# Decay differences of four heads as one 15-row bf16 matmul on rows laid out by DMA, and exp(a) broadcast by DMA

## The edit

`seg` becomes one matmul with 15 rows of contraction: for a group of four heads, 12 rows hold the three parts of the four a[t] against a 0/1 pattern, and 3 rows of -1 stand against the parts of a[l] of all four heads side by side in 512 columns, so that PSUM holds a[t] - a[l], and ScalarE's scale of -1 goes. The rows are put in place by DMA: GpSimd splits a into three parts (now in slot 18, and not in the tail), the parts go to DRAM, and 24 loads a stage bring them into `segl` and `segr` (one row set at each of four partition bases, filled once with -1 and the pattern). exp(a) goes to DRAM too, and 8 loads a stage lay it out over the channels in `e_sb`, now for the whole stage; the broadcast matmuls, ScalarE's copy, GpSimd's split of exp(a) and the negated copy of a go. The core of the diff:

```diff
 DECAY_SLOT = {True: 15, False: 14}
+SPLIT_SLOT = 18
 STAT_SLOT = {True: 8, False: 24}
...
+def row_group(g):
+
+    return 32 * (2 * (g // 4) + g % 2), g // 2 % 2
+
+
 def w_groups():
...
         causal = sb("causal", [P, P])
-        sel = sb("sel", [R3, HEADS], BF16)
-        selq = sb("selq", [R3, INTER], BF16)
+        own = sb("own", [P, 5 * REP - 3])
+        segl = sb("segl", [P, 2, ST], BF16)
         ones = sb("ones", [P, P])
...
         gm = sb("gm", [P, NQ, P])
-        e_sb = sb("e_sb", [P, XB, P])
+        segr = sb("segr", [P, NQ, 2, 4 * P], BF16)
+        e_sb = sb("e_sb", [P, XB, ST])
         xpad = sb("xpad", [P, 2, HEADS, 2 * HDIM])
...
+        a_dram = [nc.dram_tensor(f"a_parts{s}", [R3 * ST], BF16, kind="Internal").ap() for s in range(NST)]
+        e_dram = [nc.dram_tensor(f"e_rows{s}", [HEADS * ST], F32, kind="Internal").ap() for s in range(NST)]
         w_dram = [nc.dram_tensor(f"spline_w{i}", [P * WROW], F32, kind="Internal").ap() for i in range(3)]
...
+            def spread(s):
+
+                sp.wait_ge(sm["parts_ready"], s + 1)
+                sp.dma_start(a_dram[s].rearrange("(p t) -> p t", p=R3), a3[:]).then_inc(sm["st_parts"], 16)
+                sp.wait_ge(sm["exp_acum"], s + 1)
+                sp.dma_start(e_dram[s].rearrange("(p t) -> p t", p=HEADS),
+                             dl[0:HEADS, :]).then_inc(sm["st_exp"], 16)
+                sp.wait_ge(sm["st_parts"], 16 * (s + 1))
+                sp.wait_ge(sm["st_exp"], 16 * (s + 1))
+
+                if s:
+                    sp.wait_ge(sm["y_off"], NQ * s)
+                for n in range(8):
+                    rows = bass.AP(e_dram[s].tensor, n * ST, [[0, HDIM], [8 * ST, XB], [1, ST]])
+                    sp.dma_start(e_sb[HDIM * n:HDIM * n + HDIM, :, :], rows).then_inc(sm["ld_e"], 16)
+
+                if s:
+                    sp.wait_ge(sm["seg_psum"], 32 * s)
+                else:
+                    sp.wait_ge(sm["pattern"], 2)
+                for n in range(4):
+                    base, h0 = 32 * n, 16 * (n // 2) + n % 2
+                    for c in range(REP):
+                        row = HEADS * c + h0
+                        tall = bass.AP(a_dram[s].tensor, row * ST, [[2 * ST, 4], [8 * ST, 2], [1, ST]])
+                        sp.dma_start(segl[base + 4 * c:base + 4 * c + 4, :, :], tall).then_inc(sm["ld_rows"], 16)
+                        flat = bass.AP(a_dram[s].tensor, row * ST, [[P, NQ], [2 * ST, 8], [1, P]])
+                        m = base + 4 * REP + c
+                        sp.dma_start(segr[m:m + 1, :, :, :].rearrange("p q f (j l) -> p q (f j) l", j=4),
+                                     flat).then_inc(sm["ld_rows"], 16)
+
             load_x(1)
+            spread(0)
             for s in range(1, NST - 1):
                 load_x(s + 1)
+                spread(s)
                 store(s - 1)
                 load_res(s)
+            spread(NST - 1)
             store(NST - 2)
...
                 if k == 0:
-                    pe.wait_ge(sm["a3_ready"], r + 1)
+                    pe.wait_ge(sm["ld_rows"], 16 * N_SEG * (r + 1))
...
                     pe.wait_ge(sm["seg_read"], 32 * r + k - 1)
-                c = cols(q)
-                heads = sel[:, 8 * (g // 2) + g % 2:8 * (g // 2) + 8:2]
-                nc.tensor.matmul(bank[:, :].rearrange("p (h l) -> p h l", h=4), a3n[:, c], rep(heads, P),
-                                 start=True, stop=False, skip_group_check=True)
-                for j in range(4):
-                    h = head(g, j)
-                    last = nc.tensor.matmul(bank[:, j * P:(j + 1) * P], sel[:, h:h + 1].broadcast_to([R3, P]),
-                                            a3[:, c], start=False, stop=True, skip_group_check=True)
+                base, f = row_group(g)
+                last = nc.tensor.matmul(bank[:, :], segl[base:base + 5 * REP, f, q * P:(q + 1) * P],
+                                        segr[base:base + 5 * REP, q, f, :], start=True, stop=True)
                 last.then_inc(sm["seg_psum"], 1)
...
                     pe.wait_ge(sm["b_ready"], s + 1)
-                    pe.wait_ge(sm["e3_ready"], s + 1)
+                    pe.wait_ge(sm["exp_acum"], s + 1)
                     for q in range(NQ):
                         end = cols(q).stop
                         last = nc.tensor.matmul(pseg[1][:, q * HEADS:(q + 1) * HEADS],
-                                                e3[:, end - 1:end].broadcast_to([R3, P]), sel[:, :],
-                                                start=True, stop=True)
+                                                dl[0:HEADS, end - 1:end].broadcast_to([HEADS, P]),
+                                                ident[0:HEADS, 0:HEADS], start=True, stop=True)
                     last.then_inc(sm["et_psum"], 1)
...
                             yd(r, k - YD_LAG)
-                        if g == 1:
+                        if g == 3:
                             pe.wait_ge(sm["xpad_ready"], NQ * r + q + 1)
                             if not q:
                                 pe.wait_ge(sm["po_free"], r + 1)
-                            for j in range(XB):
-                                last = nc.tensor.matmul(pm[:, j * P:(j + 1) * P], selq[:, j * P:(j + 1) * P],
-                                                        e3[:, cols(q)], start=True, stop=True)
-                            last.then_inc(sm["e_psum"], 1)
-                        if g == 3:
-
-                            pe.wait_ge(sm["e_ready"], NQ * r + q + 1)
                             if q >= 2:
...
                         slot = lm[:, k % 4, :]
-                        nc.scalar.activation(slot, pseg[k % 2][:], ACT.Relu, scale=-1.0).then_inc(sm["seg_read"], 1)
+                        nc.scalar.activation(slot, pseg[k % 2][:], ACT.Relu).then_inc(sm["seg_read"], 1)
                         act.wait_ge(sm["seg_read"], 32 * r + k + 1)
                         nc.scalar.activation(slot, slot, ACT.Exp, scale=-1.0).then_inc(sm["l_ready"], 1)
-                        if g == 2:
-                            act.wait_ge(sm["e_psum"], NQ * r + q + 1)
-                            if q:
-                                act.wait_ge(sm["y_off"], NQ * r + q)
-                            nc.scalar.activation(e_sb[:].rearrange("p a b -> p (a b)"), pm[:],
-                                                 ACT.Copy).then_inc(sm["e_ready"], 1)
                     if A and k in FILL[B]:
...
                         act.wait_ge(sm["dt_exp"], s + 1)
+                        if s:
+                            act.wait_ge(sm["st_exp"], 16 * s)
                         nc.scalar.activation(dl[:], de[:], ACT.Ln, bias=1.0).then_inc(sm["dt_log"], 1)
...
                             dve.wait_ge(sm["o_psum"], NQ * r + q + 1)
-                            dve.wait_ge(sm["e_ready"], NQ * r + q + 1)
-                            V.tensor_tensor(y[:, :, cols(q)], pm[:].rearrange("p (a l) -> p a l", a=XB), e_sb[:],
-                                            ALU.mult).then_inc(sm["y_off"], 1)
+                            dve.wait_ge(sm["ld_e"], 16 * 8 * (r + 1))
+                            V.scalar_tensor_tensor(y[:, :, cols(q)], pm[:].rearrange("p (a l) -> p a l", a=XB), 0.25,
+                                                   e_sb[:, :, cols(q)], ALU.mult, ALU.mult).then_inc(sm["y_off"], 1)
                         if g == 6:
...
                         dve.wait_ge(sm["ad_ready"], s + 1)
+                        if s:
+                            dve.wait_ge(sm["exp_acum"], s)
                         for t in range(NQ):
...
-            def split3(dst, src, tmp):
-
-                def rounded(m, a):
-                    return Gp.tensor_tensor(dst[0:m, :], a[0:m, :], ones[0:m, 0:1].broadcast_to([m, ST]), ALU.mult)
-
-                link(rounded(R3, src))
-                m = 2 * HEADS
-                link(Gp.tensor_tensor(tmp[0:m, :], src[0:m, :], dst[0:m, :], ALU.subtract))
-                link(rounded(m, tmp))
-                m = HEADS
-                link(Gp.tensor_tensor(tmp[0:m, :], tmp[0:m, :], dst[0:m, :], ALU.subtract))
-                return rounded(m, tmp)
+            def split(s):
+
+                pool.wait_ge(sm["scan_done"], s + 1)
+                if s:
+                    pool.wait_ge(sm["st_parts"], 16 * s)
+                n = R3
+                for c in range(REP):
+                    src = dw if c else acum
+                    tiles = "p (h b l) -> p b h l"
+                    out = a3[0:n, :].rearrange(tiles, b=BATCH, h=HB)
+                    val = src[0:n, :].rearrange("p (b h l) -> p b h l", b=BATCH, h=HB)
+                    one = bass.AP(ones, 0, [[P, n], [0, BATCH], [0, HB], [0, P]])
+                    ins = Gp.tensor_tensor(out, val, one, ALU.mult)
+                    if c < REP - 1:
+                        link(ins)
+                        n -= HEADS
```

(48 more changed lines are left out.)

## What the kernel has to compute

```python
dt = clip(softplus(dt + dt_bias)); Ad = -exp(A_log) * dt
A_cum = jnp.cumsum(Ad, axis=-1)                       # per head, within a chunk
L = jnp.exp(_segment_sum(Ad))                         # exp(A_cum[l] - A_cum[t]) for t <= l, else 0
G = jnp.einsum('bclhn,bcshn->bclsh', Cm, Bm)
Y_diag = einsum(G * L, xdt)
Y_off = jnp.einsum('bclhn,bchpn->bclhp', Cm, states) * exp(A_cum)
y = Y_diag + Y_off + D * x
y = rmsnorm(y * silu(gate)) * norm_w
out = x + y @ out_proj_w.T + (silu(xn @ gate_w.T) * (xn @ up_w.T)) @ down_w.T
```

## The kernel as it stood

| | before |
|---|---|
| time, median of 3 runs | 997.57 us (995.67 to 999.2) |
| the profiled execution: time / span | 997.82 / 996.0 us |
| busy, share of span: TensorE, VectorE, ScalarE, GpSimd | 86%, 73%, 57%, 48% |
| mean share of the 16 DMA engines, queue of the loads and stores | 6.9% |
| chain that ended last: TensorE, VectorE, ScalarE, GpSimd | 63%, 23%, 4%, 1% |
| `seg`, wide matmul (L506): count, mean of one | 256, 390 ns |
| `seg`, narrow matmuls (L510): count, mean of one | 1024, 220 ns |
| granted TensorE clock, mean | 0.973 |
| median from issue to landing of x and result tiles of 256 KB | 3.9, 3.1 and 2.3 us |

### Its profile

How to read it: one execution, slowest core, us unless ns; L and a number is a source line. 1 busy time by engine, 2 the same in 40 slices (tenths; PEclk the granted TensorE clock), 3 DMA queues, 4 the chain that set the end, 5 groups by cost and what they waited for, 6 DMA issues and landing times.

```text
span 996.0 us, 16282 instructions
## 1 busy us (share of the span) xinstructions
PE 860.3 (86%) x6336; PEld 611.5 (61%) x6336; DVE 727.8 (73%) x996; ACT 572.6 (57%) x1068; POOL 481.2 (48%) x372
## 2 busy tenths in 40 slices
PE   0027997999899998999899998999889998999895
PEld 0016874667566675667666675667656675667553
DVE  7998748677577867778587867678487867678555
ACT  2025456763757547763767447664667547764682
POOL 5985166354543626344453627345353626245352
PEclk9998999999989999999999998999999999999997
DMA  5052000000200010000200011000200000000100
GB/s 179 0 169 107 1 22 1 2 1 1 65 1 1 1 35 30 1 2 1 64 1 1 2 32 32 1 1 1 65 1 1 2 22 22 2 1 1 43 1 22
DMA packets 18811, 23.34 MB, mean 23 GB/s; under 512 B 2384, under 2 KB 17712, under 8 KB 18224
## 3 DMA queue, kind: packets, MB, share of 16 engines
q1 hardware_dynamic: 18736, 22.31, 6.9%
HBM read 14.94 MB, written 7.36 MB: 22 GB/s over the span
## 4 chain that ended last, share of the span: by engine, by line
PE 63%; DVE 23%; issue 7%; ACT 4%; POOL 1%; DMA 1%; SPq 0%; DVEq 0%; ACTq 0%; POOLq 0%
PE ps L478 23%; PE ps L486 14%; PE ps L529 6%; DVE acc L972 5%; PE ps L506 5%; PE ps L510 4%; PE ps L670 4%; DVE lm L353 3%; DVE wv L366 2%; ACT lm L816 2%; DVE wv L367 2%; PE ps L537 2%; ACT lm L818 2%; PE ps L678 2%; DVE inter L993 1%
## 5 line engine op out<-in xcount | busy, mean ns | idle before, releaser
L353 DVE TENSOR_TENSOR lm<-lm,gm 128x512 f32<-128x512 f32 x200 | 176.9, 888 | 119.0 <-ACT lm L818 118.9
L816 ACT ACTIVATE lm<-ps 128x512 f32<-128x512 f32 x256 | 151.9, 593 | 158.7 <-PE ps L510 157.9
L818 ACT ACTIVATE lm<-lm 128x512 f32<-128x512 f32 x256 | 161.6, 631 | 8.0
L353 POOL TENSOR_TENSOR lm<-lm,gm 128x512 f32<-128x512 f32 x56 | 75.1, 1341 | 166.4 <-ACT lm L818 166.4
L972 DVE SCALAR_TENSOR_TENSOR acc<-pre,cw,acc 128x512 f32<-128x512 f32 x144 | 150.4, 1045 | 5.2 <-ACT halo L771 5.1
L529 PE MATMUL ps<-lm,xpad 128*32 128x128 f32 x2048 | 109.7, 289 | 25.3 <-DVE y L960 16.7
L486 PE MATMUL ps<-wdn,inter 128*128 128x256 f32 x512 | 127.0, 392 | 0.0
L478 PE MATMUL ps<-xnt_h,win_h 128*128 128x512 f32 (+1 forms) x176 | 81.5, 463 | 52.7 <-DVE xnt_l L983 38.2
L478 PE MATMUL ps<-xnt_h,wgu_h 128*128 128x512 f32 x256 | 107.1, 419 | 3.7 <-DVE gz L1011 3.3
L733 ACT ACTIVATE th<-ps 128x512 f32<-128x512 f32 x96 | 57.4, 598 | 91.7 <-PE ps L478 91.3
L510 PEld LDWEIGHTS ps<-a,sel 96*128 96x128 bf16 x1024 | 79.5, 98 | 43.0 <-issue 12.2
(11 more groups left out here) (153 smaller groups left out, 1609.9 us busy)
## 6 DMA issues: line engine op xcount, KB each, us to landing
xin<-in_hidden_states SPq DMA_DIRECT2D x16, 256.0 KB, 3.9
res<-in_hidden_states SPq DMA_DIRECT2D x16, 256.0 KB, 3.1
out<-res SPq DMA_DIRECT2D x16, 256.0 KB, 2.3
spline_w<-wv SPq DMA_DIRECT2D x2, 1032.0 KB, 3.9
raw_in<-in_in_proj_w SPq DMA_DIRECT2D x1, 1376.0 KB, 8.6
fr<-in_frac SPq DMA_DIRECT2D x1, 1032.0 KB, 5.0
spline_w<-u SPq DMA_DIRECT2D x1, 1032.0 KB, 8.4
gz<-spline_w SPq DMA_DIRECT2D x1, 1024.0 KB, 6.2
```

Of the source, the lines that this page charges most:

```text
L353: return eng.tensor_tensor(slot, slot, gm[:, k // G, :].unsqueeze(1).broadcast_to([P, 4, P]), ALU.mult)
L816: nc.scalar.activation(slot, pseg[k % 2][:], ACT.Relu, scale=-1.0).then_inc(sm["seg_read"], 1)
L818: nc.scalar.activation(slot, slot, ACT.Exp, scale=-1.0).then_inc(sm["l_ready"], 1)
```

## Measured

The edit cost 1.5% of the run time.

| | before | changed |
|---|---|---|
| time, median | 997.38 us (995.67 to 999.2) | 1013.46 us (1007.28 to 1015.6) |
| ratio, 95% interval | | 1.0151 [1.0101, 1.0201] |
| the profiled execution: time / span | 997.82 / 996.0 us | 1014.98 / 1013.2 us |
| granted TensorE clock, mean | 0.973 | 0.922 |

What follows compares the result with a forecast made beforehand. The prediction took TensorE to bound the stages after set-up. From 997.6 us it took 45 for the groups' share of the chain and added 16 at the start: about 969 us, range 943 to 1000.

Steps and rivals of the forecast that it cites:

- one 512-column matmul, which I take at the 0.22 us of the old wide one: Decay differences of each four-head group: the one matmul left was to hold TensorE 0.22 us, against 0.45 us before.
- the 0.23 us a group put down as saved: In each group, the four narrow matmuls with one weight load each would go, freeing 0.23 us of TensorE.
- TensorE's part of the sum, 59 us: Over all 256 groups, 0.23 us each would free 59 us of TensorE, not all of it ending the run.
- half of the chain's 90 us: Groups held 9% of the chain of waits, 90 us; about half, 45 us, was to come off the run.
- The 16 us at the start: First stage: GpSimd's split, pattern and row loads would delay the first group from 139.1 to 155, costing 16 us once.
- The loads hide from the second stage on: Later stages: 32 loads, 14 us of issue, would fit in the 38 us before the next first group.
- The way to a slower time that was named: Row loads landing singly at 2.3 us, 59 us against 38; seven stages wait 21 us each: about 1115 us; slower 0.18.

## Afterwards

### Why the prediction was wrong

The forecast was 969 us, 28 faster; the change measured 1013.46, 16 slower. The main cause is the 15 rows of contraction. With the same single matmul, the same columns, loads and waits, but contraction over all 128 rows, the kernel took 965.9 us: 47.6 us of the time hang on the number of rows. (That run sums the differences of four groups, so its result is not the wanted one.) They are lost in two ways. TensorE loses time around most groups, in every stage; and in the last part, where only the state-space work of the last 512 tokens is left, the clock that TensorE is granted stays low. The first way shows in three stages at the same granted clock: before, with 15 rows and with 128 (window, length, busy time with number of instructions of TensorE, its weight load, VectorE, ScalarE and GpSimd, granted clock, DMA share, GB/s):

```profile
366.60:478.60 112.00, 105.82 (x789) 74.82 (x787) 82.46 (x119) 70.10 (x131) 52.36 (x43) 0.98 0.05 15
...
379.10:489.50 110.40, 102.25 (x647) 67.11 (x646) 81.63 (x119) 67.58 (x127) 45.77 (x37) 0.98 0.13 28
...
369.90:475.40 105.50, 97.91 (x648) 67.84 (x646) 81.17 (x119) 67.68 (x127) 45.87 (x37) 0.98 0.14 29
```

At 0.98 each, the change gains 1.6 us a stage and 128 rows gain 6.5. The 4.9 us between them make about 34 us in seven stages (an estimate from these rows; the seven, at whatever clock, differ by 37.8). The last part adds 11.7, 56.6 us against 44.9. A second cause, 15 us at the start, was forecast.

- **The step that failed: "one 512-column matmul, which I take at the 0.22 us of the old wide one".** That one had 96 rows. With 15 rows the group holds TensorE for 0.32 us up to the next matmul, and with 32 or 64 rows too; with 128 rows for 0.23 ahead of the feed-forward's matmuls. The second matmul behind the group starts 0.19 us later with 15 rows than with 128 (0.65 against 0.46 us after the group, ahead of a projection), and against the kernel before only 0.08 us earlier. So the 0.23 us a group put down as saved was 0.08 for the 133 groups that a projection, a feed-forward matmul or a transpose follows. For the 114 ahead of `yd`, 0.54 went to 0.32, which is the 0.22 forecast, and 128 rows give nothing more there. TensorE's part of the sum, 59 us, was thus about 114 x 0.22 + 133 x 0.08 = 36; with 128 rows, which save 0.27 us at the 133, it would be 61. (The 9 groups that another group follows are left out.)

  Where the time goes is seen in the loads of the weights, which are instructions of their own (PEld); here that of a group and that of the projection behind it, with 15 rows and then with 128:

```profile
424.89 0.09 PEld L548 LDWEIGHTS ps<-segr,segl 15*128 15x128 bf16 x1 [0.20 <-issue]
425.21 0.19 PEld L521 LDWEIGHTS ps<-xnt_h,win_h 128*128 128x128 f32 x1 [0.23 <-issue]
...
424.59 0.10 PEld L548 LDWEIGHTS ps<-segr,segl 128*128 128x128 bf16 x1 [0.24 <-ACT lm L847]
425.02 0.19 PEld L521 LDWEIGHTS ps<-xnt_h,win_h 128*128 128x128 f32 x1 [0.33 <-DVE inter L1020]
```

  The group's matmul starts at 424.89 in the one and at 425.02 in the other. With 128 rows the next weights are loaded from its very start on, hidden behind it; with 15 rows their load begins only 0.32 us later, together with their matmul (over the trace 0.00 and 0.31 us ahead of a projection or a feed-forward matmul; with 32 and 64 rows 0.31 too). Why the load waits no row tells. The Trainium skill, "TensorEngine Tiling (Array Packing)", section "Tiling Modes", says that a change of the tiling mode drains TensorE, and lists tiles of 32 and of 64 rows as modes of their own, and 128 rows by 32 columns too. The runs agree: 15, 32 and 64 rows cost 0.09 us that 128 rows do not, and with 128 rows 0.32 stays just where `yd`, with its 32 columns, follows. The page gives no price; here it is 0.09 us up to the next matmul and 0.19 up to the second.

- **What the prediction left out: the clock.** It took TensorE at the clock of the profile before (0.973) throughout. With 15 rows the clock falls to 0.50 (1.2 GHz) behind the waits at the start of the last part, and stays there, with TensorE busy for 52.22 of 56.60 us: 32 slots take 56.6 us where they took 45.0. With 128 rows it falls at the same place and is back at 1.00 about 7 us later, and the part takes 44.9. The matmul issued twice with 15 rows left the clock at 0.53 and the time at 1023.67 us, so it isn't the count of matmuls. With 64 rows it was 0.60, with 32 rows 0.54. What the clock costs in the earlier stages is not clear: with 15 rows one stage at 0.94 took 114.7 us, but another at 0.94 took 110.7, no more than those at 0.98 (110.4). The Trainium skill, "TensorE: Matmul & The Clock Gate", Part 1, says that the clock follows how busy TensorE has been; by the profile's busy time alone (2.00 of 2.00 us in both runs) the stay at 0.50 would not have been seen coming, so the measurement decides here. Whether the rows act on the clock by themselves or by what happens around each group stays open, as nothing was run that moves one alone. The last part speaks for the rows themselves: there 30 of the 32 groups stand ahead of `yd`, where a group holds TensorE as long with 128 rows as with 15 (at the lower clock 0.53 to 0.57 us and 0.53), and only 128 rows bring the clock back. It is no proof, since 12 of them stand behind a full matmul.

- **What half of the chain's 90 us would give, 45 us: not with 15 rows.** The prediction took the groups' share of the chain that ended last and halved it. From the first group to the last the kernel before took 834.0 us; with 15 rows it took 836.9, a loss of 2.9; with 128 rows 787.4, a gain of 46.6. So the halving came out for a matmul that keeps the 0.22 us and gets the clock back, and this one does neither. That it comes out so closely is in part luck: the gain of 46.6 also holds the broadcast matmuls, which the sum left out, and 0.27 us saved, not 0.23, at 133 groups.

- **The 16 us at the start: right.** GpSimd came to the split at 122.00 and to the end of the pattern at 138.9; the first group started at 154.4 against 139.1, where 155 was forecast. Two small misses cancel: the pattern was done 2 us sooner than reckoned, and from there to the first group it took 15.5 us and not 14. With the split and the pattern put ahead of the layer-norm step the first group started at 141.7 and the kernel took 996.6 us; 4.3 of the 17 us came from the first stage's 32 slots, whose clock was 0.91 and not 0.89, which the forecast had not priced. With that and 128 rows the kernel took 951.2 us.

- **The loads hide from the second stage on: right.** The last of 32 is issued about 18 us before the group that wants it, and TensorE waits for a load once in the run, 14.4 us, at the start. The way to a slower time that was named, row loads landing one after another at 2.3 us, did not come about: 24 row loads were issued in 14 us, and no stage after the first waited for them. The slower time came by a way that was not named.

### What to carry to other kernels

A matmul of few rows is not a cheaper matmul: in a stream of full ones price it by its columns plus what it costs the matmuls behind it (here 0.19 us up to the second), and look in the trace for both, at the weight loads too. When a change takes rows away from TensorE's work, look at the granted clock first, stretch by stretch, above all where little other work for TensorE is left. Whether the 15 rows padded with zeros to 128, which would keep the result, reach the 965.9 us was not run. And rows moved by DMA need their first fill as early as the engine that makes it is free: here 23 us of earlier start for GpSimd's part was worth about 15 us of the whole.

### What the runs showed of the hardware that was not expected

- More work made the kernel faster: 128 rows and not 15, 113 of them of no use, took 965.9 us and not 1013.46.
- A busy TensorE can stay at the lower clock: 62.26 of 64.80 us busy at a granted 0.53.
- 15, 32 and 64 rows of contraction cost alike, 0.32 us a group ahead of a full matmul; with 128 rows it was 0.23, and the 96-row matmul of the kernel before took 0.22.
- Where two groups follow each other at once (8 places), their matmuls start 0.004 us apart with 15 and with 32 rows, which lie in different row sets there, and 0.23 us apart with 64 and 128, which share rows.
